# 1/Z from a seed, a residual and a series in place of a reciprocal, and a new order of work in the attention part of a fused attention and mixture-of-experts kernel

### What does this kernel compute?

```python
# x: (32, 128, 128), ctx: (32, 128, 128)
q = layernorm(x) @ Wq + bq;  k = ctx @ Wk + bk;  v = ctx @ Wv + bv    # 16 heads of 8
qp = elu(q) + 1.0
kp = elu(k) + 1.0
def step(sums, inp):                       # scan over the sequence
    q_t, k_t, v_t = inp
    sums = sums + einsum('bhd,bhk->bhdk', k_t, v_t)
    return sums, einsum('bhdk,bhd->bhk', sums, q_t)
Z = cumsum(qp, axis=1)
x = x + (res / Z) @ Wo + bo

h = layernorm(x)
bids = sigmoid(h @ conf_w.T + conf_b) * wealth           # 8 experts
top_bids, selected = top_k(bids, 2)
combine = sum(one_hot(selected, 8) * softmax(top_bids)[..., None], axis=2)
x = x + sum(combine[:, e] * ((silu(h @ gate_w[e].T) * (h @ up_w[e].T)) @ down_w[e].T) for e in range(8))
```

### Which lines change?

- Z is summed with a negative sign. ScalarE makes a seed of 1/Z by an exponential of Z's bit pattern read as an integer (`z_seed`); VectorE multiplies the seed by -Z (`front_zerr`); ScalarE forms a polynomial of the result with two squares (`z_series`); VectorE joins seed and polynomial in two operations (`front_rz`). The reciprocal is gone.
- On VectorE the three `weights` operations stand ahead of `mask_scores(u, 2)`, and `front_rz` ends the body.
- On ScalarE the third score copy stands ahead of the query's exponential (and, in the last body, ahead of the norm), and that exponential stands behind `tail_x2`.
- On TensorE the third scores stand ahead of the query's projection, and the logits ahead of the first half of `front_values(u + 2)`.
- On GpSimd the scatters go in pairs, the second pair behind a wait for the third scores, the third pair behind a wait for the fourth, and `tail_weights` stands ahead of the last pair.

```diff
--- before.py
+++ after.py
@@ -15,6 +16,8 @@
 P = 128
 WSCALE = 64.0
 EPS = 1e-5
+SEED_SCALE = -math.log(2.0) / 2 ** 23
+SEED_BIAS = -129.0 * math.log(2.0) - 0.0299
 
 
 def attention_moe_kernel(nc, x_tok, ctx_t, qk_pack, vo_pack, w_pack, out_tok):
...
@@ -98,6 +101,10 @@
         Kexp = [sb(f"Kexp{i}", [P, NCH, 4, CH]) for i in range(2)]
         Vexp = [sb(f"Vexp{i}", [P, NCH, RJ, 32]) for i in range(2)]
         Z = sb("Z", [P, UT])
+        zinv = sb("zinv", [P, UT])
+        zser = sb("zser", [P, UT])
+        seed_bias = sb("seed_bias", [P, 1])
+        half_one = sb("half_one", [P, 1])
         Pm = sb("Pm", [P, 2, RJ, SPAN])
         oT = sb("oT", [P, UT])
 
...
@@ -522,14 +534,21 @@
                 if u >= 2:
                     tail_rows(u - 2, par)
                 if last(u):
-                    dispatch(u - 2, range(UB - 1))
+                    dispatch(u - 2, [0, 1])
                 if not first(u):
                     tail(u - 1)
                 if u >= 2 and not last(u):
-                    dispatch(u - 2, range(UB - 1))
+                    dispatch(u - 2, [0])
+                    pool.wait_ge(scores_ps, UB * u + 3)
+                    dispatch(u - 2, [1])
+                    pool.wait_ge(scores_ps, UB * u + 4)
                 if u >= 2:
-                    dispatch(u - 2, range(UB - 1, UB))
-                if not first(u):
+                    dispatch(u - 2, [2])
+                if not first(u) and not last(u):
+                    tail_weights(u - 1, 1 - par)
+                if u >= 2:
+                    dispatch(u - 2, [3])
+                if last(u):
                     tail_weights(u - 1, 1 - par)
 
 
@@ -538,6 +557,8 @@
             made(pool.memset(minus_half[:], -0.5))
             made(pool.memset(eps[:], EPS))
             made(pool.memset(minus_one[:], -1.0))
+            made(pool.memset(seed_bias[:], SEED_BIAS))
+            made(pool.memset(half_one[:], 0.5))
             made(pool.memset(per_scale[:], 1.0 / WSCALE))
             made(pool.memset(zero[:], 0.0))
             made(pool.memset(causal[:], 1.0))
@@ -638,6 +659,22 @@
                     act.activation(Kexp[par][:, :, j, :], kT[:].rearrange("p (c s) -> p c s", s=CH), ACT.Copy,
                                    scale=headmask[:, j:j + 1]).then_inc(kexp_done, 1)
 
+            def z_seed(u):
+
+                act.wait_ge(z_done, UB * (u + 1))
+                if first(u):
+                    act.wait_ge(const_made, N_EARLY)
+                else:
+                    act.wait_ge(rz_done, u)
+                act.activation(zinv[:], Z[:].bitcast(I32), ACT.Exp, bias=seed_bias[:], scale=SEED_SCALE).then_inc(zseed_done, 1)
+
+            def z_series(u):
+
+                act.wait_ge(zerr_done, u + 1)
+                act.activation(zser[:], Z[:], ACT.Square, bias=1.0).then_inc(zsq_done, 1)
+                act.wait_ge(zsq_done, u + 1)
+                act.activation(zser[:], zser[:], ACT.Square, bias=half_one[:]).then_inc(zser_done, 1)
+
             def off_scores(u, b):
 
                 act.wait_ge(scores_ps, UB * u + b + 1)
@@ -679,19 +716,25 @@
                 if not last(u):
                     front_keys(u + 1, 1 - par, range(2))
                     front_copy_x(u + 1)
+                if last(u):
+                    off_scores(u, 2)
                 if not first(u):
                     tail_norm(u - 1, 1 - par)
                 if not last(u):
+                    off_scores(u, 2)
+                if not last(u):
                     front_neg(u + 1, 1)
-                    front_exp(u + 1, 1)
-                off_scores(u, 2)
                 if not first(u):
                     tail_x2(u - 1, 1 - par)
                 if not last(u):
+                    front_exp(u + 1, 1)
+                z_seed(u)
+                if not first(u):
+                    tail_exp1(u - 1)
+                if not last(u):
                     front_keys(u + 1, 1 - par, range(2, 4))
-                if not first(u):
-                    tail_exp1(u - 1)
                 off_scores(u, 3)
+                z_series(u)
                 if not first(u):
                     tail_exp2(u - 1)
                     tail_rows(u - 1, 1 - par)
@@ -818,9 +861,20 @@
                     dve.wait_ge(o_done, u)
                 for b in range(UB):
                     cols = slice(b * L, (b + 1) * L)
-                    dve.tensor_tensor_scan(Z[:, cols], ones[:], qT[par][:, cols], 0.0, ALU.mult, ALU.add).then_inc(z_done, 1)
-                dve.wait_ge(z_done, UB * (u + 1))
-                dve.reciprocal(Z[:], Z[:]).then_inc(rz_done, 1)
+                    dve.tensor_tensor_scan(Z[:, cols], ones[:], qT[par][:, cols], 0.0, ALU.mult, ALU.subtract).then_inc(z_done, 1)
+
+            def front_zerr(u):
+
+                dve.wait_ge(zseed_done, u + 1)
+                dve.tensor_tensor(Z[:], Z[:], zinv[:], ALU.mult).then_inc(zerr_done, 1)
+
+            def front_rz(u):
+
+                dve.wait_ge(zerr_done, u + 1)
+                dve.scalar_tensor_tensor(zinv[:], Z[:], 2.0, zinv[:], ALU.add, ALU.mult).then_inc(zlin_done, 1)
+                dve.wait_ge(zlin_done, u + 1)
+                dve.wait_ge(zser_done, u + 1)
+                dve.scalar_tensor_tensor(Z[:], zser[:], 0.75, zinv[:], ALU.add, ALU.mult).then_inc(rz_done, 1)
 
             def mask_scores(u, b):
                 dve.wait_ge(off_done, UB * u + b + 1)
@@ -1004,17 +1058,19 @@
                     elu_k(u + 1, 1 - par)
                 mask_scores(u, 1)
                 front_z(u, par)
+                for m in range(3):
+                    weights(u, par, m)
                 mask_scores(u, 2)
                 if not last(u):
                     elu_q(u + 1, 1 - par)
-                for m in range(3):
-                    weights(u, par, m)
+                front_zerr(u)
                 if not first(u):
                     tail_bids(u - 1)
                     tail_choose(u - 1)
                 mask_scores(u, 3)
                 if not first(u):
                     tail_place(u - 1)
+                front_rz(u)
 
             def first_keys(js):
 
@@ -1223,15 +1279,16 @@
                 values(u, par, 0)
                 if not last(u):
                     front_transpose_x(u + 1)
+                scores(u, par, 2)
+                if not last(u):
                     front_project_q(u + 1)
-                scores(u, par, 2)
                 if not first(u):
                     tail_x2(u - 1, 1 - par)
                 values(u, par, 1)
+                if not first(u):
+                    tail_logits(u - 1)
                 if u < UNITS - 2:
                     front_values(u + 2, par, 0)
-                if not first(u):
-                    tail_logits(u - 1)
                 scores(u, par, 3)
                 values(u, par, 2)
                 if not first(u):
```

More of the change, by code:

```diff
@@ L1 @@
+import math
 from contextlib import ExitStack
@@ L242, in attention_moe_kernel @@
         o_done = sem("o_done")
+        zseed_done = sem("zseed_done")
+        zerr_done = sem("zerr_done")
+        zsq_done = sem("zsq_done")
+        zser_done = sem("zser_done")
+        zlin_done = sem("zlin_done")
         rz_done = sem("rz_done")
@@ L307, in attention_moe_kernel @@
         ROWS_AT = 19
-        N_EARLY = 12
-        N_MADE = 32
+        N_EARLY = 14
+        N_MADE = 34
         def units(engine, body):
@@ L690, in body @@
                 if not last(u):
-                    front_keys(u + 1, 1 - par, range(2, 4))
+                    front_exp(u + 1, 1)
+                z_seed(u)
                 if not first(u):
                     tail_exp1(u - 1)
+                if not last(u):
+                    front_keys(u + 1, 1 - par, range(2, 4))
                 off_scores(u, 3)
+                z_series(u)
                 if not first(u):
```

### What did one profiled run look like?

One profiled execution on the slowest core, in us unless ns is written; L12 is line 12 of the kernel. 1 busy time (PEld: TensorE's weight loads), 2 busy tenths in 40 slices (PEclk: granted clock), 3 DMA queues, 4 the chain that ended last, 5 costly groups with the idle time before them and its releaser, 6 DMA issues.

```text
span 375.7 us, 12241 instructions
## 1 busy us (share of the span) xinstructions
PE 300.9 (80%) x4430; PEld 250.1 (67%) x4430; DVE 289.5 (77%) x754; ACT 217.7 (58%) x440; POOL 208.8 (56%) x299
## 2 busy tenths in 40 slices
PE   7768879886869787669689979989999999997300
PEld 5545666564747565457568969879899899897200
DVE  5898977899999999998987677786665665655265
ACT  4674925848386583842356886657677667664200
POOL 5201116747767676787467758777555656653300
PEclk9999975899998999885869999999999999999955
DMA  7304040140501404010134322454857766321098
GB/s 255 126 3 141 3 143 0 45 156 16 161 26 48 154 30 129 12 49 30 34 61 74 75 49 64 126 134 91 228 145 184 193 154 199 95 65 25 12 344 320
DMA packets 47721, 39.44 MB, mean 105 GB/s; under 512 B 32550, under 2 KB 39084, under 8 KB 47664
## 3 DMA queue, kind: packets, MB, share of 16 engines
q1 hardware_dynamic: 43344, 30.20, 27.9%
q0 software_dynamic: 4320, 8.47, 8.2%
HBM read 15.16 MB, written 12.21 MB: 73 GB/s over the span
## 4 chain that ended last, share of the span: by engine, by line
PE 48%; DVE 29%; issue 8%; ACT 7%; DMA 5%; SPq 2%; POOLq 0%; DVEq 0%; ACTq 0%
DVE Pm L830 6%; PE bank L1288 4%; PE scores L1148 4%; PE bank L1307 4%; PE bank L1289 4%; PE bank L1290 4%; PE bank L1308 4%; PE bank L1309 4%; PE scores L1288 3%; PE scores L1289 3%; PE scores L1290 3%; DVE w_lo L901 3%; PE bank L1164 3%; DMA w_hi<-by_token 2%; DVE stats L765 2%
## 5 line engine op out<-in xcount | busy, mean ns | idle before, releaser
L580 POOL DMA_INDIRECT by_token<-y_sb,row_meta x71 | 78.3, 1103 | 53.7 <-ACT y_sb L718 37.3
L1061 DVE TENSOR_TENSOR Kexp<-hid,hid_hi 128x512 f16<-128x512 f32 x71 | 49.1, 693 | 35.7 <-ACT hid_hi L734 34.8
L516 POOL DMA_INDIRECT by_expert<-token_rows,rows_to x64 | 64.4, 1007 | 19.7 <-issue 19.7
L1055 DVE SCALAR_TENSOR_TENSOR hid<-scores,silu 128x512 f32<-128x512 f32 x71 | 48.0, 687 | 14.7 <-PE scores L1290 11.8
L1148 PEld LDWEIGHTS scores<-qT,Kexp 32*128 32x128 f32 x1024 | 38.2, 221 | 25.1 <-DVE Pm L830 12.7
L734 ACT ACTIVATE hid_hi<-hid 128x512 f16<-128x512 f32 x71 | 44.7, 629 | 17.2 <-DVE hid L1055 15.4
L727 ACT ACTIVATE silu<-bank 128x512 f32<-128x512 f32 x71 | 42.0, 596 | 17.4 <-PE bank L1290 17.3
L1148 PE MATMUL scores<-qT,Kexp 32*128 32x128 f32 (+1 forms) x1024 | 42.9, 314 | 10.3 <-DVE Pm L830 8.2
L646 ACT ACTIVATE Pm<-scores 128x512 f32<-128x512 f32 x32 | 18.8, 589 | 45.0 <-PE scores L1148 45.0
L1307 PE MATMUL bank<-w_hi,hid_hi 128*128 x248 | 43.2, 219 | 1.8 <-DVE Kexp L1061 1.8
L830 DVE TENSOR_TENSOR Pm<-scores,causal 128x512 f32<-128x512 f32 x64 | 40.8, 680 | 4.3 <-ACT Pm L646 3.8
(11 more groups left out here) (284 smaller groups left out, 729.8 us busy)
## 6 DMA issues: line engine op xcount, KB each, us to landing
w_raw<-in_w_pack_dram SPq DMA_DIRECT2D x8, 768.0 KB, 5.3
x_all<-in_x_tok_dram SPq DMA_DIRECT2D x8, 256.0 KB, 5.6
cT<-in_ctx_t_dram SPq DMA_DIRECT2D x8, 256.0 KB, 5.5
w_hi<-by_token SPq DMA_DIRECT2D x4, 512.0 KB, 7.6
w_lo<-by_token SPq DMA_DIRECT2D x4, 512.0 KB, 8.0
out_dram<-x_all SPq DMA_DIRECT2D x8, 256.0 KB, 6.0
by_expert<-pad_row SPq DMA_DIRECT2D x9, 130.0 KB
by_token<-y_sb,row_meta POOLq DMA_INDIRECT x71
```

Source lines behind the costliest of these rows:

```text
L516: pool.indirect_dma_start(by_expert, bass.IndirectOffsetOnAxis(ap=rows_to[u % 2][:, s, b:b + 1], axis=0), token_rows[u % 2][:, b, s, :], N ...
L580: pool.indirect_dma_start(by_token, bass.IndirectOffsetOnAxis(ap=row_number[:, i % METAS, s, 1:2], axis=0), y_sb[:, k, s, :], None, bounds ...
L1061: dve.tensor_tensor(hid_lo[:, k % 2, slot, :], hid[:, slot, :], hid_hi[:, k % 2, slot, :], ALU.subtract).then_inc(lo_done, 1)
```

### How fast was the old version?

| quantity | value |
|---|---|
| time, median of 3 (lowest to highest) | 376.22 us (374.21 to 381.22) |
| the profiled execution, its time / its span | 377.42 us / 375.7 us |
| TensorE (PE) busy, whole span | 300.9 us (80%) |
| VectorE (DVE) busy | 289.5 us (77%) |
| ScalarE (ACT) busy | 217.7 us (58%) |
| GpSimd (POOL) busy | 208.8 us (56%) |
| mean granted TensorE clock | 0.909 of full |
| chain that ended last | PE 48%, DVE 29%, issue 8%, ACT 7%, DMA 5% |

### What did the forecast say?

VectorE was taken to pace the attention bodies, TensorE those at a low clock. 7.8 us from shorter arithmetic in six bodies plus 1 us net for the order made 8.8 us less: 367.5 us, range 361 to 375 us.

### Faster or slower?

Change in run time: -2.7%.

The changed kernel took 364.5 us (median of 10, 362.3 to 367.71), the kernel before 375.64 us (median of 10, 372.07 to 381.22). The ratio is 0.9734, with a 95% interval from 0.9685 to 0.9783: 2.66% or 10.0 us less (0.0266 x 375.64), faster by over 2%. The ratio, like those of the experiments, is taken over the executions in the faster of two states, so it is not the quotient of the two medians. The profiled execution took 367.5 us, its span was 365.7 us, against 375.7 us of before.

The account below looks back on a forecast made before the run.

Parts of the forecast that it names:

- VectorE binds: Attention bodies: VectorE sets the pace; 3.35 us reciprocal out, 2.06 us in, 1.3 us less per body, 10.3 us in all.
- The new order should add a little: Attention bodies: third scores ahead of the query projection, weight work filling VectorE's gap, less some seed waiting; 1 us net gain.
- ScalarE has room for 1.8 us more in each body: Attention bodies: ScalarE, busy 14.28 of 22 us, can take three added operations of 0.60 us each.
- Two bodies at a low clock lose their gain: About two of eight attention bodies: TensorE's work bounds the time, most gain is lost, leaving 6 x 1.3 us, 7.8 us.
- GpSimd's scatters could cost 15 us: Last scatter pair, ahead of the next front's scale: 2.5 us on the chain in six bodies, time near 383 us.

### Why was the prediction right or wrong?

The prediction was 367.5 us in a range from 361 to 375 us; the time was 364.5 us, a gain of 10.0 us where 8.8 us were forecast. Direction, size and range held. The split of the gain, 7.8 us for the shorter arithmetic and 1 us for the new order, did not, so that the good sum is in part luck: neither part measured by itself gave anything like its share.

**Main cause of the outcome: shorter work on the engine that paces the attention bodies, in an order that leaves it nothing to wait for.** VectorE's 1/Z went from 3.353 us to three operations of 2.06 us together, and a body at the full clock from 21.83 to 20.23 us, with VectorE busy 19.54 of it. Both halves are needed. With the arithmetic alone, in the old order, the kernel took 387.52 us, ratio 1.0331 [1.0222, 1.0441]. With the new order alone and the reciprocal at the end of the body it took 377.71 us, ratio 1.0104 [1.0066, 1.0142]. Together they give 0.9734. By these ratios the arithmetic is worth some 14 us in the new order, and the order some 22 us with the new arithmetic. That VectorE's time paces the bodies in the new order was shown directly: one more operation of 0.69 us in each body made a body at the full clock 0.73 us longer (20.18 to 20.91 us) and the kernel's time 8 us longer.

**VectorE binds, 1.3 us less for each body, 10.3 us in all, 7.8 us of it in the bodies at a high clock.** The size of the exchange was right: VectorE's busy time fell by 12.3 us over the span, 10.3 us of it by this exchange. That it would come through was inferred from VectorE's share of the body (20.98 of 22 us), and that inference is the first thing that failed. VectorE was busy in the old order, but its reciprocal of 3.35 us stood where it would have waited anyway: ScalarE's copy of the third scores, which the next mask needs, ended 2.16 to 3.83 us after the running sums. With the reciprocal gone and the order kept, VectorE idled there for 2.66 us in one body and 3.88 us in the one before it, and the three new operations came on top elsewhere.

**"The new order should add a little", 1 us net.** This is the step that failed. The order is no small extra to be added: by itself, with the reciprocal at the end of the body, it made the time 1.0% longer (377.71 us), and without it the same arithmetic costs 12.4 us where both together gain 10.0 us. The prediction even named the two parts, the third scores ahead of the query's projection and weight work in the gap, but priced them as an addition to the 1.3 us when they were the condition for it. Putting back the weight work alone took the kernel to 375.88 us, all of the gain gone; with the arithmetic and the weight work moved but TensorE, ScalarE and GpSimd in the old order it took 381.74 us, with 5.9 us of new waits for the router's logits.

**ScalarE has room for 1.8 us more in each body.** Right in the ordinary bodies, where ScalarE was busy 14.28 us before and 15.65 us after, in bodies of 21.94 and 20.23 us. Its three operations took 2.06 us and not 1.8 us, and VectorE waited for none of them there. In the last body VectorE did wait for the seed, 2.4 us once.

**Two bodies at a low clock lose their gain.** Half right. VectorE writes the tile `oT` once in each body. In the profiled executions the six bodies between the first and the seventh `oT` gained 15.9 us, more than the 7.8 us forecast for six; one of the old ones had taken 25.55 us at a clock of 0.75, and none of the new did. The last body gave back 3.9 us (22.78 to 26.67 us, clock 0.65 and 0.56), with 2.7 us of one stretched operation told below, the 2.4 us for the seed and 2.1 us for the router's input in it; the old last body held 1.9 us of stretched operations. How much of this belongs to the change and how much to one execution's clock stays open. The clock is not the cause of the whole, since bodies at the full clock differ by 1.60 us (21.83 and 20.23 us).

**GpSimd's scatters could cost 15 us, by holding up the next front's scale.** They did not. In an ordinary body after, the front's scale was 1.2 us late on GpSimd but done 0.25 us before ScalarE came to it, and with GpSimd's old order put back the kernel took 366.47 us, ratio 0.9783 [0.9702, 0.9863], no clear difference. Behind the last body it is otherwise: in the profile after, the chain of work that ended last runs through GpSimd from 180.81 to 195.63 us, six scatters and the last norm's scale among it, which it did not before. It does so with GpSimd's old order too (179.62 to 194.62 us), so that the new order of the scatters is not what put it there. What it costs was not tested; the stretch from the last `oT` to the end of the span grew by 0.8 us.

What stays open: how the new order's value splits further among TensorE's third scores, its logits and ScalarE's copy, which were not run one by one; whether another place for the new steps would have made the arithmetic pay in the old order, or another place for the reciprocal the new order; and what comes on top of the 0.7 us of one more operation in bodies at a lower clock.

### What carries over to other kernels?

A busy engine is not a bound engine at every point: before an operation is made shorter, look at what the next one on that engine waits for, and when it is there. Here a reciprocal of 3.35 us covered a gap of 2.2 to 3.8 us, so the cheaper arithmetic alone was a loss. The same arithmetic with 1.87 us of other work moved into the gap, and with the third scores that end the gap made some 1.2 us earlier, was the gain. The Trainium skill, page "Perfetto Trace Analysis", section "Optimization Strategy", advises to find the gaps between slices of the contended engine and what blocks them; this case agrees, and adds that the gap (2.66 us in the body shown) was seen in full only once the work that hid it had gone.

### What did the runs show of the hardware?

Small VectorE operations can take many times their length while GpSimd runs a full-width operation. In the last body after, a cast of 1x8 elements took 2.90 us; the same cast took 0.159 us in the kernel before. Timeline of the kernel after:

```profile
158.22 2.90 DVE L971 CAST full<-full_u 1x8 f32<-1x8 uint32 x1
...
158.82 2.27 POOL L513 TENSOR_TENSOR token_rows<-x2hat,token_rows 128x512 f16<-128x512 f32 x2
```

The cast ends at 161.12 us and GpSimd's pair at 161.09 us. The cast's start lies 0.60 us before the pair's, inside a scatter of GpSimd (157.83 to 158.79 us). In the kernel before two router operations were hit the same way in two bodies (1.20 us where 0.23 us is usual, 1.14 for 0.16 us) beside the same GpSimd pair; they ended at 170.96 us and the pair at 170.94 us. With one more VectorE operation in each body it was another operation of 1x8 elements, 2.98 us for 0.16 us, that ended with the pair (166.97 and 166.93 us). The Trainium skill, page "SBUF — State Buffer", section "SBUF: two separate sides", says that VectorE and GpSimd share a port pair as an exclusive lock, held for a whole instruction, which an operation of VectorE needs in a two-port mode or with two inputs in SBUF. The trace agrees so far as the ends coincide; which mode the cast ran in is not seen, and no run here moved the two apart by itself, so the cause is argued and not shown.

ScalarE's full-width operations differ with their form: the seed's exponential, reading Z's bits as integers, took 0.720 us and the square with a bias from a tile 0.722 us, the square with a constant bias 0.622 us. What sets the difference was not tested.
